# Attention scores for the row maximum: where their matmuls stand within a step

**Profile.** One profiled execution on the slowest core, in us unless ns is written; L12 is line 12 of the kernel. 1 busy time (PEld: TensorE's weight loads), 2 busy tenths in 40 slices (PEclk: granted clock), 3 DMA queues, 4 the chain that ended last, 5 costly groups with the idle time before them and its releaser, 6 DMA issues.

```text
span 2622.1 us, 50026 instructions
## 1 busy us (share of the span) xinstructions
PE 2421.6 (92%) x14783; PEld 1225.9 (47%) x14783; DVE 1643.9 (63%) x2278; ACT 1424.4 (54%) x2074; POOL 1285.9 (49%) x1258
## 2 busy tenths in 40 slices
PE   5799999999999978799999999999999989999979
PEld 3244444444444434354555455555554545545544
DVE  4366666665666547677676576676666665775746
ACT  3355555555555551476376465475474573763742
POOL 2255555555555551177175274373472571671751
PEclk8899999999999998999999999999999999999979
DMA  4688888888888872165154153252351451451520
GB/s 110 200 225 236 243 241 239 243 238 242 238 231 238 248 223 54 47 143 129 29 134 110 40 140 84 64 129 71 86 138 48 103 133 30 118 128 29 139 50 33
DMA packets 398198, 367.31 MB, mean 140 GB/s; under 512 B 248930, under 2 KB 284338, under 8 KB 398146
## 3 DMA queue, kind: packets, MB, share of 16 engines
q1 hardware_dynamic: 365474, 252.87, 38.5%
q0 software_dynamic: 32672, 113.79, 13.4%
HBM read 178.86 MB, written 81.79 MB: 99 GB/s over the span
## 4 chain that ended last, share of the span: by engine, by line
PE 25%; POOL 14%; issue 10%; DVE 4%; ACT 3%; POOLq 1%; ACTq 1%; DMA 0%; DVEq 0%; SPq 0%
PE bank L1654 13%; PE bank L1516 9%; POOL gated L2109 6%; POOL g_t L2099 5%; POOL sq_sum L2117 2%; DVE conv L1880 2%; POOL xdec L2088 2%; PE bank L1547 1%; ACT y L1732 1%; PE bank L1682 1%; PE bank L1628 1%; ACT conv L1694 1%; PE bank L1536 0%; DVE gated_l L2077 0%; PE bank L1527 0%
## 5 line engine op out<-in xcount | busy, mean ns | idle before, releaser
L1516 PE MATMUL bank<-xT_hi,w_pair 128*128 128x512 f16 x2048 | 637.1, 383 | 30.9 <-ACT gate L1710 28.9
L2099 POOL TENSOR_TENSOR g_t<-acum_slot,cb_diag 128x512 f32<-128x512 f32 x256 | 320.2, 1272 | 389.9 <-ACT acum_slot L1722 389.9
L948 ACT ACTIVATE probs<-bank 128x512 f32<-128x512 f32 x512 | 304.8, 597 | 356.7 <-PE bank L866 351.8
L1880 DVE SCALAR_TENSOR_TENSOR conv<-bank,chan,conv 128x510 f32<-128x510 f32 (+2 forms) x480 | 351.7, 745 | 226.7 <-ACT conv L1694 199.9
L1516 PE MATMUL bank<-xT_lo,w_pair 128*128 128x512 f16 x1024 | 391.8, 383 | 0.0
L1000 DVE TENSOR_REDUCE neg_max<-bank 128x2 f32<-128x512 f32 x512 | 323.7, 684 | 93.0 <-PE bank L846 92.6
L1516 PEld LDWEIGHTS bank<-xT_hi,w_pair 128*128 128x128 f16 x2048 | 202.5, 99 | 275.3 <-ACT gate L1710 33.6
L1654 PE MATMUL bank<-wout,gated_h 128*128 128x512 f16 x1024 | 307.0, 382 | 3.2 <-DVE gated_l L2077 2.5
L2109 POOL TENSOR_TENSOR gated<-y,gate 128x512 f32 (+1 forms) x128 | 210.1, 1642 | 65.0 <-DVE y L1923 65.0
L2117 POOL TENSOR_TENSOR sq_sum<-sq_sum,y 128x512 f32<-128x512 f32 x128 | 162.8, 1272 | 97.3 <-ACT y L1732 97.2
L986 DVE SCALAR_TENSOR_TENSOR q_l<-bank,q_h 128x512 f16<-128x512 f32 x128 | 87.6, 685 | 195.5 <-ACT q_h L921 195.5
(11 more groups left out here) (214 smaller groups left out, 4123.0 us busy)
## 6 DMA issues: line engine op xcount, KB each, us to landing
acum_slot<-acum_rows SPq DMA_DIRECT2D x128, 512.0 KB, 3.9
pair_raw<-_L_attn_b_in_proj_w_dram POOLq DMA_DIRECT2D x64, 512.0 KB, 5.8
pair_cut<-w_pair POOLq DMA_DIRECT2D x64, 512.0 KB, 3.6
rope_raw<-in_L_attn_a_Wq_rope_dram SPq DMA_DIRECT2D x64, 256.0 KB, 5.5
out_raw<-L_attn_b_out_proj_w_dram POOLq DMA_DIRECT2D x64, 256.0 KB, 6.5
q_b<-q_h SPq DMA_DIRECT2D x128, 128.0 KB, 2.3
q_a<-q_h SPq DMA_DIRECT2D x128, 128.0 KB, 2.4
q_a<-q_l SPq DMA_DIRECT2D x128, 128.0 KB, 2.6
```

Source lines behind the costliest of these rows:

```text
L948: nc.scalar.activation(probs[u][:, :, :].rearrange("p e q -> p (e q)"), st_bank[u % 2][:, :], ACT.Exp, scale=EXP_SCALE).then_inc(exp_done, 1)
L1516: last = nc.tensor.matmul(proj_bank(r, z, h)[:, :], x, w_, start=i == 0, stop=i == len(passes) - 1)
L1880: nc.vector.scalar_tensor_tensor(acc[:, :, back:], src[:, :, 0:256 - back], chan[:, ds(t0, 1), 3 - back], acc[:, :, back:], ALU.mult, ALU. ...
L2099: nc.gpsimd.tensor_tensor(g_t[u][:, :], acum_k[k][:, e, h * HALF:(h + 1) * HALF], cb_diag[:, 4 * h:4 * h + 4, :].rearrange("p t l -> p (t ...
```

**Starting point.**

| what | before |
|---|---|
| time, median of 3 runs | 2626.86 us |
| profiled execution: its own time / span | 2623.67 / 2622.1 us |
| granted TensorE clock, mean over the span / 300 to 880 us | 0.973 / 1.00 |
| PE busy of 200 us, from 500 to 700 us (attention) | 194.30 us |
| DVE busy in the same stretch | 121.31 us |
| ScalarE (ACT) busy in the same stretch | 116.51 us |
| GpSimd (POOL) busy in the same stretch | 113.43 us |
| share of the DMA engines in the same stretch | 0.85 |
| PE idle before L846 for DVE's L1000, 100 to 880 us | 14.8 us in 65 waits |
| one step: from a transpose at L854 to the next (501.43 to 514.82 us) | 13.39 us |

**Reference program.**

```python
q_c = (c_q @ Wq_up).reshape(b, s, N_HEADS, HEAD_DIM)      # 128 heads of 4
q_r = (x @ Wq_rope).reshape(b, s, N_HEADS, ROPE)          # 64 per head
k_c = (c_kv @ Wk_up).reshape(b, s, N_HEADS, HEAD_DIM)
k_r = x @ Wk_rope
scores = (einsum('bqhd,bkhd->bhqk', q_c, k_c) + einsum('bqhd,bkd->bhqk', q_r, k_r)) / scale
attn = softmax(scores, axis=-1)                           # subtracts the row maximum
out = einsum('bhqk,bkhd->bqhd', attn, v_c)
```

**Change tried.** The eight products for the maximum are handed out differently over the units of a step: n = 0, 1, 2, 3 go one each to units 2, 3, 4, 5, then 4 and 5 to unit 6, 6 and 7 to unit 7. Before, units 4 to 7 held two each. DVE's and ScalarE's programs and all waits are as before.

```diff
                         scores(pr, k, u)
                         if u < 6 and has(pr + 3):
                             project(pr + 3, k + 3, u // 3, u % 3)
-                        if u >= 4 and has(pr + 2):
-                            scores_for_max(pr + 2, k + 2, 2 * u - 8)
-                            scores_for_max(pr + 2, k + 2, 2 * u - 7)
+                        if has(pr + 2):
+                            for n in ((), (), (0,), (1,), (2,), (3,), (4, 5), (6, 7))[u]:
+                                scores_for_max(pr + 2, k + 2, n)
                         if u == 1 and has(pr + 1):
                             turn_max(pr + 1, k + 1)
```

**Forecast.** The prediction took TensorE to bound the attention. Waits of 0.61 instead of 0.67 to 0.70 us a step, 0.06 to 0.1 us over 62 steps, gave 4 to 6 us less: 2622 us, range 2612 to 2630 us.

**After the run.** The kernel needs nearly the same time, 0.2% less.

| what | before | after |
|---|---|---|
| time, median | 2623.49 us (15 runs) | 2618.30 us (15 runs) |
| ratio after / before, 95% interval | | 0.998 (0.9972 to 0.9988) |
| profiled execution: its own time / span | 2623.67 / 2622.1 us | 2617.77 / 2616.2 us |
| one plain step (between transposes at L854, 501.43 to 514.82 and 501.50 to 514.80) | 13.39 us | 13.30 us |
| first to last transpose at L854 (63 intervals) | 839.3 us | 832.7 us |

The kernel is 5.2 us faster (2623.49 - 2618.30); by the interval of the ratio the gain lies between 3.1 and 7.3 us. The two traces put it in the attention: from the first to the last transpose at L854 6.6 us are gone, from the whole span 5.9 us. Before and behind the attention the traces agree within about 1 us (2622.1 - 839.3 = 1782.8, 2616.2 - 832.7 = 1783.5).

A forecast was written before the change was run, and what follows sets the result against it.

The forecast's parts named there:

- the two chances: For the whole kernel's time: 0.46 faster by over 0.2%, 0.44 within 0.2%; slower by over 0.2% had 0.10.
- TensorE is the bound, and its work is unchanged.: In the attention: TensorE's queue is nearly full, other engines mostly wait for it, and matmul work stays the same.
- Only the waits for the reductions can be won or lost.: In the attention: only TensorE's waits for reductions of the maximum can change, 0.67 to 0.70 us before, 0.61 after.
- Before, products 4 and 5 wait 0.30 and 0.37 us: In each 13.39 us attention step before: products 4 and 5 start late behind the joined reductions, 0.67 us lost.
- After, product 2 waits 0.32 us: In a step after: product 2, due 2.82 us after unit 3, starts at 3.14, reduction 0 standing behind the query part.
- After, product 5 waits 0.29 us for reduction 3.: In a step after: product 5 stands 0.87 us behind product 3 but needs 1.16 us, a wait of 0.29 us.
- The early product 0 gains little.: In unit 2 after: product 0 comes early, but DVE's order holds its reduction back; little gain, no size given.
- 0.06 to 0.1 us a step over 62 steps.: In the attention's steps: waits of 0.61 instead of 0.67 to 0.70 us, together 4 to 6 us less.
- The other side: a query part 0.15 us later.: In a step after: ScalarE takes the low query part up late, product 2's wait eats the gain, about 2631 us.

**Why the prediction was right, and what it missed.**

The prediction was 2622 us, 4 to 6 us less than the 2626.86 us first measured, with a range of 2612 to 2630 us. Measured were 2618.30 us, 5.2 us less than the 2623.49 us of the kernel before over 15 runs. 3.4 us of the 3.7 us between forecast and median are the lower median of the kernel before. The gain is 0.2% of the time, right on the line between the two chances that the prediction had about even (0.46 for faster by over 0.2%, 0.44 for within 0.2%). It is a small difference of two sums of waits, and a single error of 0.04 us in a wait, as there was one, is half of it: that the sum came out so near is in part luck.

The main cause: TensorE waits less for the two PSUM banks of the products. In a step of before, two waits for VectorE's reductions add up to 0.67 us; after, two others add up to 0.56 us. The waits read from the rows thus differ by 0.11 us, and a plain step takes 13.30 instead of 13.38 us. With the reductions cut to 32 of 256 columns (222 ns instead of 685) the schedules came to 12.70 us (before) and 12.71 us (after) a step, and to 2589.5 and 2587.2 us: without that wait nothing of the 0.08 us a step is left.

- *TensorE is the bound, and its work is unchanged.* Right: TensorE (PE) runs through the same matmuls. With the waits taken away by short reductions, the step fell by 0.59 us from the kernel after and by 0.68 us from the kernel before.
- *Only the waits for the reductions can be won or lost.* Missed, at little cost here: TensorE also waits at the start of unit 0 for the landing of the DMA that brings the row of maxima. These waits add up to 8.2 us in the trace of before and 6.1 us in that of after; with short reductions they grew by about 6 us in either kernel and took back a part of the gain.
- *Before, products 4 and 5 wait 0.30 and 0.37 us, because the four reductions of products 2 to 5 stand back to back.* Right: when the changed kernel had product 2 alone moved back beside product 3, both waits came back, the step took 13.39 us, and the ratio to before was 0.9996 (0.9984 to 1.0007).
- *After, product 2 waits 0.32 us, because reduction 0 stands behind VectorE's low query part.* Measured 0.28 us: reduction 0 starts 0.61 us behind the start of the query part, where 0.64 was taken without a row for it, and the query part starts 0.01 us earlier. With the query part put behind reductions 0 and 1 the wait was gone, the step fell to 13.02 us and the kernel took 2604.5 us, 13.8 us less.
- *After, product 5 waits 0.29 us for reduction 3.* Measured 0.28 us.
- *The early product 0 gains little.* Missed: it costs. With product 0 in unit 3, beside product 1, the kernel took 2608.9 us, 9.4 us less than with product 0 early. The prediction's own terms have it: product 2 would be due 1.30 + 0.44 + 1.30 = 3.04 us behind the start of unit 3, with a wait of 0.10 us to 3.14 instead of 0.32. In unit 2 it lengthens the way to unit 3 by 0.22 us, and it is unit 3's exponential that lets ScalarE and VectorE go on to the query part on which reduction 0 waits. A product put early delays its own reduction here.
- *0.06 to 0.1 us a step over 62 steps.* Measured 0.08 us; 62 x 0.08 = 5.0 us, of 5.2 us measured. In the two traces the waits for the row of maxima differ by a further 2.1 us, and the last two intervals by 0.9 us the other way; how much of that is scatter between executions one trace each cannot tell.
- *The other side: a query part 0.15 us later.* It did not come: it starts 1.75 us after unit 3 (504.22 to 505.97), against 1.76 before.

The Trainium skill (VectorE: DVE Perf Modes, the section on the TRN2 errata) gives 120 cycles plus one per element for an operation from PSUM at 0.96 GHz; worked out from it, an estimate, a reduction of 512 elements takes 0.66 us and one of 64 takes 0.19 us. The traces have 0.685 and 0.222 us, near it and somewhat above.

**What to carry to other kernels.**

When two buffers in turn couple two engines, compare distances: a product can start only when the reduction two places before it is done, so what costs is a product n + 2 that stands closer behind product n on the producer than the time until that reduction is done and seen (here 0.43 us from product to reduction, 0.68 for it and 0.05 back to TensorE). Spreading helps only if it widens those distances; ask next what stands ahead of the first reduction in the consumer's fixed order, and what on the producer releases that. The same reorder of the consumer took 13.8 us off one schedule and nothing off the other, so producer and consumer are to be ordered together. And look for the next wait in line: where the step became shorter by 0.6 us, the waits for a DMA that had mostly come in time grew by about 6 us in the whole attention.

**What the runs showed of the hardware that was not expected.**

Mostly in every fourth step TensorE stands at the start of unit 0, and what it waits for is the landing of a small DMA, although the profile mostly names no releaser. Unit 0 needs the row of negated maxima, 4 KB that SyncE's queue (SP) moves into `q_b` at L685 during the step before. In the trace of before:

```profile
317.92 0.61 SPq L685 DMA_DIRECT2D q_b<-neg_row  x1
...
323.07 0.60 PE L846 MATMUL bank<-key_m,q_b 89*128 89x256 f16 x4
...
324.18 0.38 PE L864 MATMUL bank<-q_a,key_a 128*128 128x512 f16 x1 [0.51 <-issue]
```

The view of line L685 for that one transfer says how long it took to land:

```profile
DMA to landing us min/median/max: 6.2/6.2/6.2
```

In a plain step the next unit follows such a row of products by 0.44 us:

```profile
511.78 0.60 PE L846 MATMUL bank<-key_m,q_b 89*128 89x256 f16 x4
512.22 0.38 PE L864 MATMUL bank<-q_a,key_a 128*128 128x512 f16 x1
```

So the matmul of 324.18 could have started at 323.51 and starts 0.67 us later, 0.09 us behind the landing (324.09). The longest such wait of this trace has the slowest landing:

```profile
747.28 1.39 SPq L685 DMA_DIRECT2D q_b<-neg_row  x1
...
756.43 0.38 PE L864 MATMUL bank<-q_a,key_a 128*128 128x512 f16 x1 [1.73 <-issue]
```

```profile
DMA to landing us min/median/max: 9.1/9.1/9.1
```

In the last step of the walk the trace of after names it:

```profile
962.52 0.38 PE L864 MATMUL bank<-q_a,key_a 128*128 128x512 f16 x1 [2.12 <-DMA q_b<-neg_row]
```

In the eight traces unit 0 comes late 116 times in steps 4 to 59, and each time it starts 0.09 to 0.18 us behind this landing. In the trace of before it is 12 of the steps 7, 11, 15 and so on to 59. There the transfer is issued later (2.9 us behind ScalarE's copy of the row, against 1.3 to 2.1 us in the other steps, medians) and lands later (5.9 us behind its issue, against 5.0 to 5.3 us). It is not the return of the hardware loop: the loop takes steps 1 to 56 four at a time, at its returns, ahead of steps 5, 9 and so on, unit 0 of before is on time, and step 59, which lies behind the loop, waits 1.42 us. Why the transfer is late in each fourth step was not tried, nor was any kernel run with this DMA moved.

Single waits reach 1.9 us in the trace of before and scatter from step to step, and their sum is as large as the effect of the change; the plain steps told the theories apart.
